# Contracting compressed keys and values over all 128 rows of the latents in a two-layer transformer kernel

### Which function is being tuned?

```python
nq   = _rms(x @ w_cq,  g_qnorm)      # 96 wide
ckv  = _rms(x @ w_ckv, g_kvnorm)     # 32 wide
q_nope = (nq @ w_dq_nope)            # 16 heads x 32
q_rope = (nq @ w_dq_rope)            # 16 heads x 64, then turned
k_nope = (ckv @ w_dk_nope)           # 16 heads x 32
v1     = (ckv @ w_dv)                # 16 heads x 32
k1 = concat([k_nope, k_rope])        # k_rope shared by the heads
a1 = softmax(mask(q @ k1.T * scale)) @ v1
```

### Which lines change?

The two weights move out of rows 96 to 127 of `wqk` into a tile of their own, `wkv`, whose rows 0 to 95 GpSimd fills with zeros once. Both products then read all 128 rows of `cT`. The number of products, their columns and their order stay.

```diff
-        wk_nope = wqk[QL:P, 0:H1 * NOPE].rearrange("p (h n) -> p h n", h=H1)
-        wv_all = wqk[QL:P, H1 * NOPE:H1 * 2 * NOPE].rearrange("p (h n) -> p h n", h=H1)
+        wkv = sb("wkv", [P, 2, H1, NOPE])
+        wk_nope, wv_all = wkv[:, 0], wkv[:, 1]
...
-                  (wqk[QL:P, 0:H1 * NOPE], t["L1_attn_w_dk_nope"]),
-                  (wqk[QL:P, H1 * NOPE:H1 * 2 * NOPE], t["L1_attn_w_dv"]),
+                  (wk_nope[QL:P], t["L1_attn_w_dk_nope"].rearrange("k (h n) -> k h n", h=H1)),
+                  (wv_all[QL:P], t["L1_attn_w_dv"].rearrange("k (h n) -> k h n", h=H1)),
...
+            pool.memset(wkv[0:QL, :, :, :], 0.0).then_inc(s["pool_init"], 1)
...
-                    ins = mm(ps[:, :], flat(wk_nope[:, heads, :]), cT[QL:P, :])
+                    ins = mm(ps[:, :], flat(wk_nope[:, heads, :]), cT[:, :])
                 elif kind == "V1":
                     for tt in range(TT):
-                        ins = mm(ps[:, tile(tt)], cT[QL:P, tile(tt)], flat(wv_all[:, heads, :]))
+                        ins = mm(ps[:, tile(tt)], cT[:, tile(tt)], flat(wv_all[:, heads, :]))
...
-                pe.wait_ge(s["pool_init"], 5)
+                pe.wait_ge(s["pool_init"], 6)
```

### What did one profiled run look like?

One profiled execution on the slowest core, in us unless ns is written; L12 is line 12 of the kernel. 1 busy time (PEld: TensorE's weight loads), 2 busy tenths in 40 slices (PEclk: granted clock), 3 DMA queues, 4 the chain that ended last, 5 costly groups with the idle time before them and its releaser, 6 DMA issues.

```text
span 1316.5 us, 29798 instructions
## 1 busy us (share of the span) xinstructions
PE 1137.7 (86%) x10369; PEld 761.7 (58%) x10369; DVE 865.2 (66%) x1970; ACT 602.2 (46%) x1700; POOL 365.0 (28%) x289
## 2 busy tenths in 40 slices
PE   3759999988967999988987699998897689999888
PEld 2426675765633677666554466766564357676655
DVE  6774668765576476786466657777647656687764
ACT  2623655553352455455235256545524426554541
POOL 2343353200034514500003363340003334523000
PEclk9878999999976899899998699989998869998999
DMA  8500000001200000000110000000021000000002
GB/s 134 114 0 9 1 2 2 2 2 39 68 1 8 2 2 2 2 2 1 57 50 1 8 2 2 1 2 1 10 64 35 1 8 2 2 2 1 2 21 60
DMA packets 45307, 24.02 MB, mean 18 GB/s; under 512 B 20704, under 2 KB 43560, under 8 KB 45136
## 3 DMA queue, kind: packets, MB, share of 16 engines
q1 hardware_dynamic: 40880, 20.31, 6.7%
q10 hardware_dynamic: 4272, 1.70, 0.5%
HBM read 20.93 MB, written 1.40 MB: 17 GB/s over the span
## 4 chain that ended last, share of the span: by engine, by line
PE 48%; issue 32%; DVE 14%; POOL 2%; DMA 2%; ACT 1%; DVEq 1%; SPq 0%; POOLq 0%; ACTq 0%
PE bank L1209 38%; PE bank L1256 8%; DVE probT L703 2%; DVE arena L903 2%; DMA bias<-ext_dram 1%; DVE rk L824 1%; PE bank L1317 1%; DVE nmax L771 1%; DVE rk L825 1%; POOL qy L562 1%; POOL og L553 1%; POOL og L555 1%; DVE rs L619 0%; PE bank L1311 0%; DVE rs L618 0%
## 5 line engine op out<-in xcount | busy, mean ns | idle before, releaser
L1091 ACT ACTIVATE prob<-bank,nmax 128x128 f32<-128x128 f32 (+3 forms) x512 | 263.4, 529 | 114.5 <-DVE nmax L771 66.1
L1209 PE MATMUL bank<-arena 32*128 32x384 f32 (+3 forms) x3328 | 272.2, 465 | 24.9 <-DVE arena L903 22.4
L771 DVE TENSOR_REDUCE nmax<-bank 128x1 f32<-128x128 f32 (+2 forms) x384 | 171.9, 505 | 109.8 <-PE bank L1209 107.8
L1209 PEld LDWEIGHTS bank<-arena 32*128 32x128 f32 x3328 | 156.2, 196 | 119.6 <-issue 54.6
L1256 PE MATMUL bank<-cst,prob 128*128 128x128 f32 x1280 | 180.8, 283 | 24.0 <-ACT prob L1091 19.1
L1047 ACT ACTIVATE probT<-bank 128x512 f32<-128x512 f32 x176 | 101.8, 599 | 173.8 <-PE bank L1256 173.8
L1256 PEld LDWEIGHTS bank<-cst,prob 128*128 128x128 f32 x1280 | 146.4, 144 | 55.5 <-ACT prob L1091 40.5
L553 POOL TENSOR_TENSOR og<-og 128x512 f32<-128x512 f32 x16 | 20.2, 1266 | 443.5 <-DVE og L729 267.4
L1209 PE MATMUL bank<-xnT,wexp 128*128 128x512 f32 x256 | 115.6, 594 | 0.5
L1209 PE MATMUL bank<-probT,arena 128*32 128x128 f32 x2560 | 93.3, 290 | 16.6 <-DVE probT L703 16.6
L703 DVE COPY probT<-bank 128x512 f32<-128x512 f32 x144 | 95.8, 684 | 17.7 <-PE bank L1256 17.7
(11 more groups left out here) (267 smaller groups left out, 1745.5 us busy)
## 6 DMA issues: line engine op xcount, KB each, us to landing
wexp<-L_ffn_kernel_gating_EDF SPq DMA_DIRECT2D x32, 128.0 KB, 2.2
wexp<-L_ffn_kernel_up_EDF SPq DMA_DIRECT2D x32, 128.0 KB, 2.2
wexp<-L_ffn_kernel_down_EFD SPq DMA_DIRECT2D x32, 128.0 KB, 2.1
bias<-ext_dram SPq DMA_DIRECT2D x8, 256.0 KB, 10.6
xs<-x_next ACTq DMA_DIRECT2D x4, 256.0 KB, 2.7
out<-x SPq DMA_DIRECT2D x4, 256.0 KB, 3.7
wwink<-L_attn_w_wink SPq DMA_DIRECT2D x3, 256.0 KB, 4.5
wselk<-L_attn_w_selk SPq DMA_DIRECT2D x3, 256.0 KB, 4.6
```

The costliest lines, as they stand in the source:

```text
L771: ins = dve.tensor_reduce(nmax[:, r, k:k + 1], bank[r][:, c0:c0 + w], AX_X, ALU.max, negate=True)
L1091: ins = act.activation(prob[:, r, c0:c0 + w], bank[r][:, c0:c0 + w], ACT.Exp, bias=nmax[:, r, k:k + 1], accum_out=sums[:, g % 2, a, q, r:r ...
L1209: return pe.matmul(out, l, r, start=start, stop=stop, skip_group_check=True)
```

### What were the times without the change?

| what | value |
|---|---|
| median of three runs | 1319.22 us (1317.01 to 1319.35) |
| the profiled execution | 1318.2 us, its span 1316.5 us |
| PE busy | 1137.7 us (86%), 10369 matmuls |
| VectorE (DVE) busy | 865.2 us (66%) |
| ScalarE (ACT) busy | 602.2 us (46%) |
| GpSimd (POOL) busy | 365.0 us (28%) |
| chain that ended last | PE 48%, issue 32%, DVE 14%, POOL 2%, DMA 2%, ACT 1% |

### What did the forecast say?

The prediction took PE's path with its waits for DVE as the limit, so little of the saving would count: 1319.2 minus about 1, with some luck a little more; forecast 1317.8 us, 8 times in 10 between 1311.5 and 1321.

### Did it help?

Faster: a run takes 0.95% less time than it did.

| what | before | after |
|---|---|---|
| median, timed together (4 runs each) | 1318.12 us (1317.0 to 1319.35) | 1305.8 us (1303.92 to 1306.76) |
| ratio | | 0.9905, 95% interval 0.9887 to 0.9922 |
| span of the profiled execution | 1316.5 us | 1303.7 us |
| mean granted clock of PE | 0.922 | 0.938 |
| PE busy, matmuls | 1137.7 us, 10369 | 1115.3 us, 10369 |

The account below looks back on a forecast made before the run.

Parts of the forecast that it names:

- Where PE loses time: Key product with its neighbour, 32 rows: weights don't load under the product before; at most 0.3 us of PE time.
- In the 12 groups with KN1 in window 2 a shorter KN1 becomes a longer wait: Key product in window 2: next product waits for DVE's addition of the projection anyway, so its at most 0.3 us is lost.
- the prediction's sum of about 1 us: First group's value product, scores starting at once behind it: 0.1 to 0.3 us, four times, about 1 us in all.
- The values: Window 4: 0.1 us goes into the 0.30 us wait for DVE's copy; first group: 0.1 to 0.3 us saved.
- The clock: Behind the 2.02 us wait, full-height products might keep the clock up: some 3 us a batch, 12 in all; one in six.
- The way to the other side: PE meets its waits earlier, stands longer, clock falls once more a batch: 1 to 2 us each, about 1324 us.
- The zeros: GpSimd fills them once while it waits for the bias; claimed to cost nothing.

### Why was the prediction wrong?

**The main cause.** Here the clock is PE's granted clock, and low is 0.50 of full speed. In each batch the 32-row key product in the first head group, which no wait follows, cost PE 0.38 us less, and with PE's work that little earlier two low stretches of the clock shrank: one in the third head group from 6.8 us to 3.4 us, one in the fourth from 3.4 us to nothing. They give 1.1 and 1.55 us a batch of the 3.2 to 3.6 us by which a batch got shorter. What shows it: with only the keys of the second head group over 128 rows, four products in the whole kernel, all made during the first head group, it took 1305.5 us against 1318.1 us, as fast as the full change (1305.8 us), while the product ahead of the long wait in the third head group still had 32 rows and the wait still was 2.02 us.

**Where PE loses time: the place right, the size a little over the bound.** The prediction said that the 32-row key product and its neighbour lose at most 0.3 us, and that the saving turns into a longer wait for DVE's addition of the projection. In the third head group it did: the wait went from 2.02 to 2.40 us. The saving was 0.38 us. It sits on both sides of the 32-row product: the transposes ahead of it last 0.53 us to its start instead of 0.44, and it and the 96-row product behind it 2.01 us instead of 1.72. The reason given, that the weights of the 32-row product don't load under the product before, is what the trace has: their load started with the product itself, and with 128 rows it starts 0.11 us ahead of it. The Trainium skill says, on its page "TensorEngine Tiling (Array Packing)", section "Key Properties", that changing the tiling mode drains TensorE. The trace agrees, with the loss on both sides of the product.

**"In the 12 groups with KN1 in window 2 a shorter KN1 becomes a longer wait": the step that failed.** `KN1` is the key product. The prediction counted 12 equal places from two of them. In eight it was right, those in the second and third head groups. In the other four, those in the first head group, there is no projection of a group before to be added, PE goes from 454.11 - 451.57 = 2.54 us to 2.16 us without any wait, and the 0.38 us stay. That is the time that set the rest going, and for what it set going, the clock, the prediction's sum of about 1 us had no term.

**The values: right in the time directly saved, not in what it led to.** In the last window of a head group the value products and the transposes ahead of them got 0.1 us shorter each, and the wait for DVE's copy grew from 0.30 to 0.49 us. At a batch's start 0.29 us were won up to the first scores, where 0.1 to 0.3 us were forecast; the scores themselves then took 0.19 us longer (4.42 instead of 4.23 us). With the values alone over 128 rows the kernel took 1313.6 us, 3.9 us less than the kernel before, timed beside it. That is more than 4 times 0.3 us, again by the clock in part of the batches.

**The clock, named but given a chance of one in six.** The prediction had "some 3 us a batch, 12 in all" if full-height products kept the clock up behind the 2.02 us wait of the third head group. The amount came, the way was another, so that the two agree is luck. In the kernel after, the clock falls at that wait as before, and only rises sooner; and nearly half of the gain comes from a place the prediction never looked at, a wait of 3.35 us in the fourth head group that is the same in both kernels and is followed by products at 0.50 in one and at 1.00 in the other. The prediction treated the clock as a thing that a wait of a given length costs, and took low stretches of the trace before as fixed. The Trainium skill, "TensorE: Matmul & The Clock Gate", section "What's actually happening", says that the window in which the monitor behind the gate looks at PE runs freely and doesn't reset when a kernel starts. The two outcomes of one 3.35 us wait, and the two outcomes of one kernel in two of its batches, agree with that.

**Rows do count, beside the position.** With 128-row keys whose time saving was given back by a small 32-row product the kernel took 1306.1 us and the clock didn't fall in the third head group, behind a wait of 1.88 us; with 32-row keys at nearly the same times it took 1318.4 us and the clock fell behind a wait of 1.81 us, as it did before behind 2.02 us. Measured from the clock's last rise, the wait ended at nearly the same place in all three (109.87 to 109.94 us before, 109.86 to 110.10 with 128 rows, 110.11 to 110.18 with 32 rows and the small product). So the case to which the prediction gave one chance in six does happen in a kernel with 128-row keys, but it is not what acted in the kernel as changed, where the wait is 2.40 us and the clock falls. The kernels at nearly the same times still differ by 0.1 us in the length of the key product.

**The way to the other side** was right in that a slower outcome is near, not in how it comes. The prediction had PE earlier, a longer wait and one fall more at 1 to 2 us a batch, 1324 us. The run that lost time had PE later: the changed kernel with one more product of 0.4 us in each batch took 1326.1 us, and in its trace two of the three distances from batch to batch are 324.3 us instead of 317.5. The longer wait by itself, 2.40 us in the changed kernel, brought no such loss.

**The zeros** cost GpSimd 0.96 us, once, long before the bias that it waits for lands; no cost of them was found. No kernel had the new tile of weights and 32 rows throughout; but the one with only the values over 128 rows had the tile and the zeros and kept most of the old time (1313.6 us), so they can't be the main cause.

**What stays open** is why one and the same wait of 3.35 us is followed by a low clock in one kernel and not in the other, and what holds the batches to a few lengths.

### What carries over to other kernels?

Where PE's granted clock moves between its two levels inside a loop, a saving of some tenths of a microsecond on PE's path can be worth several times its size (here 0.38 us a batch and 12 us in all), and a loss can cost more than ten times its own (1.6 us in all and 20 us). Before forecasting "no change", list each low stretch of the loop with the wait ahead of it, and ask what a small shift does to each. Widen the range for that rather than move the middle. Check "the saving goes into a wait" at each of the places that the loop has, the first group above all, since the first has no predecessor to wait for. Where the gain of a change may be one of position, add or take one small product and time again: a gain that a 0.4 us product can turn into a loss isn't one of the design.

### What did the runs show of the hardware that was not expected?

- The distances between batches of nine kernels, whose work differs by 0.1 to 0.5 us, came in three sizes, near 317.5, 320.8 and 324.3 us, and in six of the nine the same one returned in every batch: as if a batch that comes early or late met the clock's changes elsewhere and were pulled back to one of the sizes. What sets them was not tested.
- Of two batches of one execution, one had the clock low for 6.8 us and the other for 3.4 us, with a difference of 0.14 us in where the work stood when it fell.
- A wait of 3.35 us on PE was followed by a low clock in one kernel and by the full clock in another.
- Behind waits of 1.8 to 2.0 us the clock fell when the key product ahead had 32 rows, and behind one of 1.88 us it stayed up when it had 128, 96 of them with zero weights. Behind 2.40 us it fell with 128 rows too.
